# Two large matmul layers by seven block products each, on eight cores, with the stages around them rewritten

## The chip, the cores and the metric

One Trainium2 chip, eight cores in two dies of four. Every core runs the same program on its own sequence of 2048 tokens with its own copy of all weights; the cores exchange nothing. The metric is the device time of the slowest core in microseconds (us). PE is TensorE, DVE VectorE, ACT ScalarE, POOL GpSimd, SP SyncE.

## The reference, cut to what matters

```python
# u: (8, 2048, 4096); one batch item a core, tokens are rows, conv and norms run along the 4096
def attn(u):                                   # an S4 long convolution
    K = s4_kernel(Lambda, p, q, B, Ct, step, 4096)
    y = irfft(rfft(u, n=8192) * rfft(K, n=8192), n=8192)[..., :4096]
    return y + D[0] * u
def ffn(x):
    W_eff = U_top*s_head @ Vh_top + U_tail*S_tail @ Vh_tail + (U_tail_r*S_tail_r)*relu(D) @ R @ Vh_tail_r
    return x @ W_eff.T + bias
x = layernorm(u + attn(u))
x = layernorm(x + ffn(x))
```

## The kernel before, in words

Activations lie with the 4096 features on partitions (32 chunks of 128) and the tokens along the free axis. A core takes its 2048 tokens in two passes of 1024. All matmul operands are bf16, sums are fp32 in PSUM.

The program first makes the convolution kernel (lines 265 to 333 on PE, 474 to 672 on DVE, 769 to 809 on ACT): many small dependent fp32 steps. Then each pass runs these stages:

- The state stage, 16 steps. `HRb` matmuls (L351, L352) and a recurrence `MTb` (L363) make the state `Z`; ACT copies each state out of PSUM (L817). Matmuls against `gw` (L356, L357, L365) sum the mean of the conv output.
- The output stage, 32 chunks. `Gb` and `Ob` matmuls (L402 to L405) make a chunk in PSUM, and DVE makes y from it in two instructions: plus (1+D) u (L701), minus the mean (L704). PE goes three chunks ahead at most (`dX`).
- The rank-4 term: `Vrb` (L412) against y, 64 matmuls with four output rows.
- Layer 1, T1 = S V y: 32 output chunks of 128 rows; two halves of 64 matmuls each (L425), a half per weight tile `W` of 128x2048. ACT scales and stores each (L841). Beside it ACT squares y (L837) and DVE adds the squares up (L712), which gives the variance that scales the rank-4 and bias rows.
- Layer 2, z = y + U T1: the same shape (L459), and for each of 64 output tiles one matmul of six rows (`Qst`, `TDR`, L454) that adds the rank-4 term and the bias in the middle of the tile's sum. DVE adds y to PSUM (L749) and gathers sums for the second norm (L755, L742).

In pass 2 the outputs of pass 1 are read back from DRAM, normalised by DVE beside layer 1 (L720, L722) and stored. The outputs of pass 2 are normalised at the end by DVE (L764, L766) and POOL (L219, L221), with the tokens still along the free axis, so the statistics are first spread over all partitions by four fp32 matmuls against `onesd` (L465, L470).

Weights come as fp32 from DRAM and are cast to bf16 by the DMA that POOL issues (L206): 128 tiles in five buffers in each pass, each issued when the tile five earlier is used up. SP's queue holds all plain DMAs. The order is written out by hand, engine by engine; semaphores tie the engines.

## Time and profile before

| | us |
|---|---|
| median of the runs | 2326.74 |
| lowest run | 2326.61 |
| span of the profiled execution, slowest core | 2324.9 |
| spans of the eight cores | 2320.8 to 2324.9 |

For the profiled execution itself only its span is on record, 2324.9 us from the first to the last instruction on the slowest core, 1.8 us under the median of the runs. Each engine runs its instructions in order. A group's busy time is the sum of its instructions' lengths with overlaps merged; neighbouring matmuls overlap in the pipeline, so the pace of a stream is read from start to start, or from busy time over count, and not from the mean of one. "Issue" is time in which the profile shows nothing that an engine waits for.

### The profile page before, as it was taken

Reading aid. Unit: us, or ns where it says so; the run is one execution under the profiler, and the core shown is the slowest. Engines: PE = TensorE matmul, PEld = TensorE weight load, DVE = VectorE, ACT = ScalarE, POOL = GpSimd, SP = SyncE. Lnnn points to the kernel's source line nnn. Section 1 sums busy time; section 2 is a strip of 40 time slices with the busy share of each in tenths; the row PEclk is TensorE's granted clock in tenths of the full one; section 3 lists DMA queues with packets and bytes.
Section 4 is the critical chain, followed back from the end, with each engine's and each line's share of the span. In section 5 each row is a group of like instructions: output and inputs, shape, how many; then the busy total and the mean of one; then the engine's idle time right before and its main releaser. Section 6 shows DMA issues by size and latency. Waiting matters only on the chain.

```text
span 2324.9 us, 23536 instructions; the slowest of 8 cores (2320.8 to 2324.9 us)
## 1 busy us (share of the span) xinstructions
PE 2109.1 (91%) x9460; PEld 948.7 (41%) x9460; DVE 700.3 (30%) x849; ACT 293.0 (13%) x443; POOL 229.4 (10%) x344
## 2 busy tenths in 40 slices
...
GB/s 171 8 46 0 37 76 79 74 81 73 73 79 81 108 109 109 109 109 109 91 59 0 98 193 189 190 106 77 73 75 71 73 73 73 73 73 73 46 90 199
DMA packets 65081, 204.80 MB, mean 88 GB/s; under 512 B 7239, under 2 KB 7369, under 8 KB 64841
## 3 DMA queue, kind: packets, MB, share of 16 engines
...
## 4 chain that ended last, share of the span: by engine, by line
PE 87%; DVE 7%; issue 5%; ACT 1%; DMA 0%; DVEq 0%; ACTq 0%
PE ps L459 39%; PE ps L425 38%; DVE tmp L701 3%; DVE Z L764 2%; PE ps L454 2%; PE ps L412 1%; PE ps L351 1%; PE ps L356 1%; PE ps L357 1%; PE ps L352 1%; PE ps L365 1%; PE ps L363 0%; PE ps L306 0%; DVE Z L766 0%; DMA B<-cst 0%
## 5 line engine op out<-in xcount | busy, mean ns | idle before, releaser
L459 PE MATMUL ps<-A,W 128*128 128x512 bf16 x2048 | 453.3, 379 | 1.2 <-ACT A L841 1.2
L459 PE MATMUL ps<-B,W 128*128 128x512 bf16 x2048 | 453.3, 379 | 1.1 <-ACT B L841 1.1
L425 PE MATMUL ps<-B,W 128*128 128x512 bf16 x2048 | 442.5, 379 | 0.0
L425 PE MATMUL ps<-A,W 128*128 128x512 bf16 x2048 | 442.5, 379 | 0.0
L425 PEld LDWEIGHTS ps<-A,W 128*128 128x128 bf16 x2048 | 200.2, 98 | 242.4 <-issue 1.4
L425 PEld LDWEIGHTS ps<-B,W 128*128 128x128 bf16 x2048 | 200.2, 98 | 242.4 <-issue 1.4
L459 PEld LDWEIGHTS ps<-A,W 128*128 128x128 bf16 x2048 | 195.1, 98 | 242.5 <-issue 16.2
L459 PEld LDWEIGHTS ps<-B,W 128*128 128x128 bf16 x2048 | 195.0, 98 | 242.5 <-issue 16.1
L749 DVE TENSOR_TENSOR B<-ps,B 128x512 bf16<-128x512 f32 x64 | 44.3, 692 | 445.7 <-PE ps L459 445.7
L749 DVE TENSOR_TENSOR A<-ps,A 128x512 bf16<-128x512 f32 x64 | 44.3, 692 | 445.6 <-PE ps L459 445.6
L206 POOL DMA_DIRECT2D W<-V x128 | 67.6, 530 | 1119.5 <-PE ps L425 985.2
L712 DVE TENSOR_TENSOR mb<-mb,tmp 128x1024 f32<-128x1024 f32 x62 | 75.9, 1224 | 269.1 <-ACT tmp L837 267.6
L206 POOL DMA_DIRECT2D W<-U x128 | 67.5, 528 | 852.2 <-PE ps L459 771.1
L854 ACT ACTIVATE tmp<-B 128x512 f32<-128x512 bf16 x64 | 40.4, 631 | 430.9 <-DVE B L749 430.9
L854 ACT ACTIVATE tmp<-A 128x512 f32<-128x512 bf16 x64 | 40.4, 631 | 430.8 <-DVE A L749 430.8
L841 ACT ACTIVATE A<-ps,Scol 128x512 bf16<-128x512 f32 x64 | 44.0, 687 | 367.9 <-PE ps L425 367.9
L841 ACT ACTIVATE B<-ps,Scol 128x512 bf16<-128x512 f32 x64 | 44.0, 687 | 367.9 <-PE ps L425 367.9
L742 DVE TENSOR_TENSOR accq<-accq,tmp 128x512 f32<-128x512 f32 x128 | 87.3, 682 | 0.0
L725 DVE TENSOR_SCALAR mb<-ps 128x512 f32<-128x512 f32 x4 | 2.8, 692 | 182.0 <-PE ps L433 182.0
L405 PE MATMUL ps<-Z,Ob 128*128 128x512 bf16 x120 | 49.6, 413 | 0.0
L454 PE MATMUL ps<-TDR,Qst 6*128 6x512 bf16 x128 | 49.2, 384 | 0.0
L764 DVE TENSOR_TENSOR Z<-A,accs 128x1024 f32<-128x1024 bf16 x22 | 46.5, 2115 | 2.6 <-ACT accq L859 2.6
...
## 6 DMA issues: line engine op xcount, KB each, us to landing
W<-V POOLq DMA_DIRECT2D x128, 512.0 KB, 6.0
W<-U POOLq DMA_DIRECT2D x128, 512.0 KB, 6.0
OUT<-Z SPq DMA_DIRECT2D x64, 512.0 KB, 3.6
...
B<-tan SPq DMA_DIRECT2D x2, 512.0 KB, 11.6
```

What stands on the lines that cost most here:

```text
L206: g.dma_start(out=W[:, (N % NW) * 2048:(N % NW + 1) * 2048], in_=src[c, :, h * 2048:(h + 1) * 2048]).then_inc(sW[N % NW], 16)
L405: m = t.matmul(o, Ob[:, b * 128:b * 128 + 128], zst(c, tb), start=False, stop=True)
L425: m = t.matmul(bank(2 * (rc % 3) + tb), W[:, w0:w0 + 128], cht(x, 16 * h + i, tb), start=(h == 0 and i == 0), stop=(h == 1 and i == 15), s ...
L454: t.matmul(o, Qst[32 * g:32 * g + 6, (oc % 8) * 128:(oc % 8) * 128 + 128], TDR[32 * g:32 * g + 6, tb * 512:tb * 512 + 512], start=False, s ...
L459: m = t.matmul(o, W[:, w0:w0 + 128], cht(u, 16 * h + i, tb), start=(h == 0 and i == 0), stop=(h == 1 and i == 15), skip_group_check=True)
L701: v.scalar_tensor_tensor(t_, ch(u, k), D1[:, 0:1], ps[k % 3][:, :], OP.mult, OP.add).then_inc(dX, 1)
L712: v.tensor_tensor(mb[:, :], mb[:, :], sq, OP.add).then_inc(dV, 1)
L742: v.tensor_tensor(accq[:, sl], accq[:, sl], tmp[:, (n % 4) * 512:(n % 4) * 512 + 512], OP.add).then_inc(dAq, 1)
L749: v.tensor_tensor(y, bank(2 * ((32 + oc) % 3) + tb), y, OP.add).then_inc(dY, 1)
L764: v.tensor_tensor(tstg[k % 6], ch(A, k), accs[:, :], OP.subtract).then_inc(dS, 1)
L841: s.activation(cht(u, rc, tb), bank(2 * (rc % 3) + tb), AF.Identity, scale=Scol[:, rc:rc + 1]).then_inc(aT1, 1)
L854: s.activation(tmp[:, (n % 4) * 512:(n % 4) * 512 + 512], cht(x, oc, tb), AF.Square).then_inc(aQ, 1)
```

## The change

Both 4096x4096 layers are split into two by two blocks: the weights into A11, A12, A21, A22 (2048x2048), the activations into B11, B12, B21, B22 (2048 features by 512 tokens). In place of eight block products there are seven (P1 to P7), on sums of blocks. DVE makes the weight sums S1 to S4 as bf16, for one row of blocks (128 output rows of each half) at a time: four `tensor_tensor` of 128x2048 for each of 16 rows of each layer and pass, n = 0 to 63. The activation sums T1 to T4 are made once for each layer: beside the conv output stage for layer 1, and at the turn between the layers ("seam") for layer 2. A product is 16 matmuls of 128x128 by 128x512.

Products that share a sum share a PSUM bank, which stays open: P6, then P7, then P4 add up in bank b; P1, then P2 in bank a; P5, then P3 in bank c. Between them ACT copies what stands there into `snap` (s6, m1, s5, s67), and DVE combines these with the finished banks into the four output blocks. Rows i = 1 to 15 of a layer run P6 P1 P5 P7 P2 P3 P4, row 0 runs P1 P3 P2 P6 P5 P7 P4.

The weight buffer has eight tiles: A11, A12 and S4 have one each, the others turn through five (`TURN`). The loads of row n+1 therefore wait for products of row n, and the sums S3, S1, S2 of row n+1 for those loads and for P5 and P7 of row n. Layer 1's outputs don't find room beside its inputs: three of the four blocks go to DRAM (`TS`) and come back at the seam (SP's queue).

Around the layers: (1+D) goes into the diagonal of `Gb`, and minus the mean is added by a matmul of two rows (`neg`, `mrow`), so the conv outputs leave PSUM by plain copies, three on ACT and one on DVE for each of eight steps, with four bf16 sums (T1, T3, T2, T4) on DVE. ACT and DVE share the state copies. The matmuls with few output rows (`gwp`, `Vrp`) go to four 32-column strips of the array with four different outputs, those with few input rows (`neg`, `Qst`) to four 32-row strips. The four matmuls of `Qst` for a row stand together ahead of P4. The second pass's output is turned by matmuls against an identity into token rows, so mean and scale are per-partition numbers, and ACT and DVE evict 16 tiles of 128x1024 each with both applied; POOL computes nothing any more.

The diff, cut to its core ("..." stands for lines left out):

```diff
+FIRST = ("P1", "P3", "P2", "P6", "P5", "P7", "P4")
+LATER = ("P6", "P1", "P5", "P7", "P2", "P3", "P4")
+ROLE = [dict(B11=0, B12=1, B21=2, B22=3, T1=4, T2=5, T3=6, T4=7),
+        dict(B11=0, B12=2, B21=5, B22=6, T1=1, T2=7, T3=3, T4=4)]
+L1_OF = dict(P1="B11", P2="B21", P3="B22", P4="T4", P5="T1", P6="T2", P7="T3")
+L2_OF = dict(P1="T2", P2="T1", P3="B12", P4="T4", P5="T3", P6="B21", P7="B22")
...
+TURN = dict(spare=0, S1=1, S3=2, S2=3, A22=4)
+FIXED = dict(A11=5, A12=6, S4=7)
+WEIGHT = dict(P1="A11", P2="A12", P3="S4", P4="A22", P5="S1", P6="S2", P7="S3")
...
+
...
+        def load_w(n, name):
+            src = IN["V"] if (n // 16) % 2 == 0 else IN["U"]
+            r = n % 16 + (16 if name in ("A21", "A22") else 0)
+            x = 2048 if name in ("A12", "A22") else 0
+            slot = {"A21": wslot(n, "S1")}.get(name, None)
+            o = 2048 * (wslot(n, name) if slot is None else slot)
+            g.dma_start(out=W[:, o:o + 2048], in_=src[r, :, x:x + 2048]).then_inc(sA[name][n % 2], 16)
...
+                g.wait_ge(dW["S4"], n + 1)
+                g.wait_ge(pP, pd(n, "P6"))
+                load_w(n + 1, "A22")
+            if last:
+                for q in range(4):
...
+                for q in range(4):
+                    load_u(1, 1, 0, q)
+                    g.wait_ge(pP, pd(n, "P5"))
...
+            if n in (19, 20, 21, 22):
+                g.wait_ge(dX, SEAM["T4e"])
+                load_u(1, 0, 0, n - 19)
...
+        def strip(o, g):
+            return o[32 * g:32 * g + 32, :]
+
+        def low_rank(n, g, o, start, pos):
+            w = slice(32 * g, 32 * g + 12)
+            return mm(o, Qst[w, pos * 128:pos * 128 + 128], TDR[w, :], start, False)
+
+        def product(n, name, o, first):
+            w = wt_(n, WEIGHT[name])
+            of = (L1_OF if (n // 16) % 2 == 0 else L2_OF)[name]
+            b = ROLE[n // 32][of]
+            for k in range(16):
+                m = mm(o, w[:, k * 128:k * 128 + 128], pc(b, k), first and k == 0, k == 15)
+            m.then_inc(pP, 1)
+
         for p in range(2):
-            u, x = R_[p], R_[1 - p]
...
+                for g in range(4):
+                    mm(strip(M, g), gwp[:, 32 * (g // 2):32 * (g // 2) + 32],
+                       u_(2 * c + g // 2, g % 2), c == 0, False)
...
+                    if st == 0 and h == 0:
+                        t.wait_ge(dM, p + 1)
+                        mm(bank(6), Sel[:, :], msb, True, True).then_inc(pMs, 1)
+                        t.wait_ge(dMr, p + 1)
+                    for g in range(4):
+                        m = mm(bank(4 * h + g), neg[32 * g:32 * g + 2, :], mrow[32 * g:32 * g + 2, :],
+                               False, True)
+                    m.then_inc(pY, 1)
...
+                            for g in range(4):
+                                kk = 16 * (g // 2) + k
+                                m = mm(strip(bank(6), g), Vrp[:, 32 * kk:32 * kk + 32], u_(kk, g % 2),
+                                       k == 0, k == 15)
+                        m.then_inc(pTd, 1)
...
-                        if h == 1:
-                            t.matmul(o, Qst[32 * g:32 * g + 6, (oc % 8) * 128:(oc % 8) * 128 + 128],
-                                     TDR[32 * g:32 * g + 6, tb * 512:tb * 512 + 512], start=False,
-                                     stop=False, skip_group_check=True)
-                        for i in range(16):
-                            w0 = (N % NW) * 2048 + i * 128
-                            m = t.matmul(o, W[:, w0:w0 + 128], cht(u, 16 * h + i, tb),
-                                         start=(h == 0 and i == 0), stop=(h == 1 and i == 15),
-                                         skip_group_check=True)
-                        m.then_inc(pP, 1)
...
+                        if i >= 2:
+                            t.wait_ge(dC21, n - 1)
+                        t.wait_ge(dW["S2"], n + 1)
+                        product(n, "P6", b, l == 0)
...
+                        t.wait_ge(sA["A11"][n % 2], 16 * (n // 2 + 1))
+                        product(n, "P1", a, True)
...
+                        t.wait_ge(dW["S1"], n + 1)
+                        product(n, "P5", c_, True)
+                        t.wait_ge(dW["S3"], n + 1)
+                        t.wait_ge(aS6, n + 1)
+                        product(n, "P7", b, False)
+                        t.wait_ge(sA["A12"][n % 2], 16 * (n // 2 + 1))
+                        t.wait_ge(aM1, n + 1)
+                        product(n, "P2", a, False)
+                        t.wait_ge(dW["S4"], n + 1)
+                        t.wait_ge(aS5, n + 1)
+                        product(n, "P3", c_, False)
...
+                    t.wait_ge(sA["A22"][n % 2], 16 * (n // 2 + 1))
+                    t.wait_ge(aS67, n + 1)
+                    if l:
...
+                        low_rank(n, 0, a, False, i)
+                        if i:
+                            low_rank(n, 1, c_, False, i)
+                        m = low_rank(n, 2, b, True, i)
+                        if i < 15:
+                            m = low_rank(n, 3, b_next, True, i + 1)
+                        m.then_inc(pLR, 1)
...
+                    product(n, "P4", b, l == 0)
...
+            for k in range(8):
+                o = (2 * h + tb) * 512 + j * 128
+                m = mm(ps[v_ % 3][:, 128 * k:128 * k + 128], zkept(k0 + k)[:, o:o + 128], identb,
+                       True, True)
+            m.then_inc(pT, 1)
...
+        def sums_123(n):
+
+            if n:
+                v.wait_ge(pP, pd(n - 1, "P5"))
+            v.wait_ge(sA["A21"][n % 2], 16 * (n // 2 + 1))
+            v.wait_ge(sA["A11"][n % 2], 16 * (n // 2 + 1))
+            v.tensor_tensor(wt_(n, "S3"), wt_(n, "A11"), wt_(n, "S1"), OP.subtract).then_inc(dW["S3"], 1)
+            v.wait_ge(sA["A22"][n % 2], 16 * (n // 2 + 1))
+            v.tensor_tensor(wt_(n, "S1"), wt_(n, "S1"), wt_(n, "A22"), OP.add).then_inc(dW["S1"], 1)
+            if n:
+                v.wait_ge(pP, pd(n - 1, "P7"))
+            v.wait_ge(dW["S1"], n + 1)
+            v.tensor_tensor(wt_(n, "S2"), wt_(n, "S1"), wt_(n, "A11"), OP.subtract).then_inc(dW["S2"], 1)
+
+        def sum_4(n):
+            if n:
+                v.wait_ge(pP, pd(n - 1, "P3"))
+            v.wait_ge(sA["A12"][n % 2], 16 * (n // 2 + 1))
+            v.wait_ge(dW["S2"], n + 1)
+            v.tensor_tensor(wt_(n, "S4"), wt_(n, "A12"), wt_(n, "S2"), OP.subtract).then_inc(dW["S4"], 1)
...
-            for k in range(NCH):
-                t_ = tmp[:, (k % 2) * TOK:(k % 2 + 1) * TOK]
-                v.wait_ge(pX, 32 * p + k + 1)
-                v.scalar_tensor_tensor(t_, ch(u, k), D1[:, 0:1], ps[k % 3][:, :], OP.mult, OP.add
-                                       ).then_inc(dX, 1)
-                v.wait_ge(dX, 32 * p + k + 1)
-                v.tensor_tensor(ch(x, k), t_, mb[:, :], OP.subtract).then_inc(dT, 1)
...
+            for st in range(8):
+                v.wait_ge(pY, 16 * p + 2 * st + 2)
+                v.tensor_copy(both(p, 1, 2 * st + 1), ps[3][:, :].rearrange("p (b x) -> p b x", b=2)
+                              ).then_inc(dYe, 1)
+                v.wait_ge(aY, 24 * p + 3 * st + 3)
+                x = {q: pcs(R[q], 2 * st, 2 * st + 2) for q in R}
+                v.tensor_tensor(x["T1"], x["B12"], x["B11"], OP.subtract).then_inc(dXs, 1)
+                v.wait_ge(dYe, 8 * p + st + 1)
+                v.tensor_tensor(x["T3"], x["B22"], x["B12"], OP.subtract).then_inc(dXs, 1)
+                v.wait_ge(dXs, 32 * p + 4 * st + 1)
+                v.tensor_tensor(x["T2"], x["B22"], x["T1"], OP.subtract).then_inc(dXs, 1)
+                v.wait_ge(dXs, 32 * p + 4 * st + 3)
+                v.tensor_tensor(x["T4"], x["B21"], x["T2"], OP.subtract).then_inc(dXs, 1)
...
+                if i == 15:
+                    for k in range(3):
+                        if k == 0:
+                            v.wait_ge(pP, pd(n, "P7"))
+                        v.wait_ge(sT[0][k], 16 * (p + 1))
+                        v.wait_ge(sT[1][k], 16 * (p + 1))
+                        seam(p, "T1", pcs(R["T3"], 5 * k, 5 * k + 5), pcs(R["B11"], 5 * k, 5 * k + 5),
+                             pcs(R["T2"], 5 * k, 5 * k + 5))
...
+                    c12()
+                if p:
+                    normalise(4 * i + 2)
+                sum_4(n + 1)
...
+            v.tensor_scalar(ost[v_ % 8], ps[v_ % 3][:, :], r[:, tl:tl + 1], nb[:, tl:tl + 1],
+                            OP.mult, OP.add).then_inc(dF, 1)
...
+        def spill_t(p, i):
+            s.wait_ge(aC11, 16 * p + i + 1)
+            s.wait_ge(dC12, 32 * p + i + 1)
+            s.wait_ge(dC21, 32 * p + i + 1)
+            s.dma_start(out=bass.AP(TS, i * 512, [[BLK, 128], [128 * BLK, 3], [1, 512]]),
+                        in_=tsall[i % 2].rearrange("p (j x) -> p j x", j=3)).then_inc(sTs[i % 2], 16)
...
+                    for j, (blk_, name) in enumerate((("T2", "P6"), ("B11", "P1"), ("T1", "P5"))):
+                        s.wait_ge(pP, pd(n, name))
+                        for k in range(3):
+                            s.dma_start(out=pcs(R[blk_], 5 * k, 5 * k + 5),
+                                        in_=TS[j, :, 2560 * k:2560 * k + 2560]
+                                        ).then_inc(sT[j][k], 16)
```

What stands in a row on PE around the end of layer 1 and the first output rows of layer 2 (L425 is layer 1, L459 layer 2, L454 the matmul of six rows), before:

```order
L425 MATMUL ps<-B,W 128x512 x448
L459 MATMUL ps<-A,W 128x512 x32
L454 MATMUL ps<-TDR,Qst 128x512
L459 MATMUL ps<-A,W 128x512 x16
L454 MATMUL ps<-TDR,Qst 128x512
L459 MATMUL ps<-A,W 128x512 x48
```

The same place now (all of PE's matmuls go through a helper on L492; `G,W` are the products):

```order
L492 MATMUL ps<-TDR,bwS 128x512
L492 MATMUL ps<-G,W 128x512 x32
L492 MATMUL ps<-TDR,Qst 128x512 x2
L492 MATMUL ps<-G,W 128x512 x80
L492 MATMUL ps<-TDR,Qst 128x512 x3
L492 MATMUL ps<-G,W 128x512 x112
L492 MATMUL ps<-TDR,Qst 128x512 x4
```

The small matmuls stood alone before every second block of 16; now they stand in fours, once in 112, and the first two stand behind only one product of layer 2.

DVE through layer 1, from the first square to the first outputs of layer 2, before:

```order
L709 COPY mb<-tmp 128x1024
L712 TENSOR_TENSOR mb<-mb,tmp 128x1024 x31
L725 TENSOR_SCALAR mb<-ps 128x512 x2
L731 SCALAR_TENSOR_TENSOR TDR<-tmp,mu,ps 128x512 x2
L733 MEMSET accs 128x1024
L734 TENSOR_SCALAR accq<-mb 128x1024
L749 TENSOR_TENSOR B<-ps,B 128x512
```

DVE in one row of layer 1 now (pass 1, row 13, which has no squares left): output C21 of the row ahead, s6 plus m1, the sums S3, S1, S2 of the next row, s67 plus m1, C22, C12, the sum S4 of the next row.

```order
L1048 SCALAR_TENSOR_TENSOR S<-ps,Scol,snap 128x512
L1056 SCALAR_TENSOR_TENSOR snap<-snap,Scol 128x512
L956 TENSOR_TENSOR W<-W 128x2048
L958 TENSOR_TENSOR W<-W 128x2048
L962 TENSOR_TENSOR W<-W 128x2048
L1082 SCALAR_TENSOR_TENSOR snap<-snap,Scol 128x512
L1095 TENSOR_TENSOR G<-snap 128x512
L1064 SCALAR_TENSOR_TENSOR S<-ps,Scol,snap 128x512
L969 TENSOR_TENSOR W<-W 128x2048
```

Where DVE had one square to add for each output chunk, it now stands in the path of the weights: PE's next row begins with P6, which needs S2 from L962.

DVE at the seam now, from C22 of the last row on (L994 makes the activation sums of layer 2, in pieces of 2560 and 512 columns; L1131 writes `TDR`, which the two `Qst` matmuls above wait for):

```order
L1095 TENSOR_TENSOR G<-snap 128x512
L994 TENSOR_TENSOR G<-G 128x2560 x6
L1064 SCALAR_TENSOR_TENSOR G<-ps,Scol,snap 128x512
L969 TENSOR_TENSOR W<-W 128x2048
L1128 SCALAR_TENSOR_TENSOR TDR<-S,masks,ps 128x512
L1131 SCALAR_TENSOR_TENSOR TDR<-S,masks,TDR 128x512
L1048 SCALAR_TENSOR_TENSOR G<-ps,Scol,snap 128x512
L1134 MEMSET S 128x1024
L1135 TENSOR_SCALAR S<-S 128x1024
L994 TENSOR_TENSOR G<-G 128x512
L994 TENSOR_TENSOR G<-G 128x2560 x3
```

Before, nothing but L725 to L734 stood there; now six activation sums stand ahead of `TDR`.

## Rows read from the trace of the kernel before

**Rows 1.** The page's head and part 1: span, busy time by engine.
```profile
span 2324.9 us, 23536 instructions; the slowest of 8 cores (2320.8 to 2324.9 us)
...
PE 2109.1 (91%) x9460; PEld 948.7 (41%) x9460; DVE 700.3 (30%) x849; ACT 293.0 (13%) x443; POOL 229.4 (10%) x344
```

**Rows 2.** The page's part 4: the chain that ended last, by line.
```profile
PE ps L459 39%; PE ps L425 38%; DVE tmp L701 3%; DVE Z L764 2%; PE ps L454 2%; PE ps L412 1%; PE ps L351 1%; PE ps L356 1%; PE ps L357 1%; PE ps L352 1%; PE ps L365 1%; PE ps L363 0%; PE ps L306 0%; DVE Z L766 0%; DMA B<-cst 0%
```

**Rows 3.** By stage: stretch, length, busy PE, PEld, DVE, ACT, POOL; PEclk; DMA.
```profile
0.00:113.90 113.90, 68.15 (x292) 63.50 (x292) 36.41 (x133) 17.37 (x49) 17.28 (x36) 1.00 0.56 91
113.90:165.60 51.70, 50.73 (x196) 20.86 (x197) 5.40 (x6) 20.19 (x34) 2.64 (x5) 0.97 0.20 30
165.60:240.90 75.30, 42.84 (x159) 14.11 (x157) 71.61 (x61) 0.00 (x0) 0.00 (x0) 0.93 0.08 15
240.90:254.90 14.00, 14.00 (x66) 5.39 (x66) 7.11 (x6) 0.00 (x0) 0.00 (x0) 1.00 0.01 1
254.90:700.60 445.70, 444.53 (x2055) 201.09 (x2055) 42.93 (x38) 77.24 (x99) 33.77 (x64) 1.00 0.44 75
700.60:1170.90 470.30, 469.28 (x2112) 200.82 (x2112) 119.58 (x190) 39.83 (x64) 47.49 (x90) 1.00 0.54 102
1170.90:1213.20 42.30, 42.27 (x188) 19.15 (x189) 5.58 (x8) 18.66 (x33) 3.17 (x6) 1.00 0.47 77
...
2217.50:2324.90 107.40, 5.37 (x8) 2.03 (x8) 97.28 (x53) 2.75 (x3) 60.16 (x20) 0.53 0.39 156
```

**Rows 4.** Groups of matmuls by line and shape (busy, mean of one; idle before).
```profile
L425 PE MATMUL ps<-A,W 128*128 128x512 bf16 x2048 | 442.5, 379 | 0.0
...
L454 PE MATMUL ps<-TDR,Qst 6*128 6x512 bf16 x128 | 49.2, 384 | 0.0
...
L412 PE MATMUL ps<-B,Vrb 128*4 128x512 bf16 x64 | 14.0, 379 | 0.0
```

**Rows 5.** DMA issues by line between 300 and 600 us (KB each, us to landing).
```profile
W<-V POOLq DMA_DIRECT2D x43, 512.0 KB, 5.9
```

**Rows 6.** The same between 1320 and 1420 us.
```profile
OUT<-Z SPq DMA_DIRECT2D x15, 512.0 KB, 4.2
W<-V POOLq DMA_DIRECT2D x14, 512.0 KB, 7.9
```

**Rows 7.** Groups of VectorE and ScalarE work by line and shape.
```profile
L742 DVE TENSOR_TENSOR accq<-accq,tmp 128x512 f32<-128x512 f32 x128 | 87.3, 682 | 0.0
L712 DVE TENSOR_TENSOR mb<-mb,tmp 128x1024 f32<-128x1024 f32 x62 | 75.9, 1224 | 269.1 <-ACT tmp L837 267.6
...
L764 DVE TENSOR_TENSOR Z<-A,accs 128x1024 f32<-128x1024 bf16 x22 | 46.5, 2115 | 2.6 <-ACT accq L859 2.6
...
L749 DVE TENSOR_TENSOR B<-ps,B 128x512 bf16<-128x512 f32 x64 | 44.3, 692 | 445.7 <-PE ps L459 445.7
...
L701 DVE SCALAR_TENSOR_TENSOR tmp<-A,D,ps 128x1024 f32<-128x1024 bf16 x32 | 40.8, 1275 | 0.2 <-PE ps L403 0.2
...
L704 DVE TENSOR_TENSOR B<-tmp,mb 128x1024 bf16<-128x1024 f32 x32 | 39.2, 1225 | 3.3
...
L817 ACT CAST Z<-ps 128x512 bf16<-128x512 f32 x60 | 32.5, 588 | 56.8 <-PE ps L363 51.9 <-PE ps L352 4.9
```

**Rows 8.** The chain in order of time, two pieces of layer 2 (start, length, what).
```profile
707.99 3.56 PE ps L459 x16
711.87 10.47 PE ps L459 x48
```

**Rows 9.** DMA from 2217 us to the end, with GB/s in 40 slices.
```profile
GB/s 0 0 0 0 0 0 194 0 193 196 194 0 170 407 247 147 97 97 0 358 250 363 0 194 0 144 410 244 173 73 121 0 334 252 385 0 194 302 284 194
...
OUT<-Z SPq DMA_DIRECT2D x32, 512.0 KB, 2.8
```

**Rows 10.** The timeline: 16 small fp32 matmuls, two records each (start, length).
```profile
89.89 6.97 PE L315 MATMUL ps<-B 128*128 128x8 f32 x32
```

**Rows 11.** The timeline after the last product: the first store of the tail.
```profile
2232.85 11.29 SPq L258 DMA_DIRECT2D OUT<-Z  x4
```

More of the change, by code:

```diff
@@ new lines, in tensor_program @@
+                    if c < 15:
+                        mm(bank((c % 2) * 2), MTb[:, :], zc(p, c, 0), False, True).then_inc(pZ, 1)
+                    t.wait_ge(dZ, 15 * p + c)
+                    if c < 15:
+                        mm(bank((c % 2) * 2 + 1), MTb[:, :], zc(p, c, 1), False, True).then_inc(pZ, 1)
+                if c and c % 2 == 0:
+                    for g in range(4):
+                        mm(strip(M, g), gwp[:, 64:96], zc(p, c - 1 + g // 2, g % 2), False, False)
+                if c == 15:
+                    for g in range(2):
+                        m = mm(strip(M, g), gwp[:, 64:96], zc(p, c, g), False, True)
+                    m.then_inc(pM, 1)
@@ L463, in tensor_program @@
[L463 to L471 removed]
+                    if c == 3:
+                        t.wait_ge(dAs, 32)
+                        t.wait_ge(dAq, 32)
+                    else:
+                        t.wait_ge(dNs, 2)
```

1143 lines of the change are left out of this document (782 added, 361 removed), and 2 rows, old and new, of the table DV_K.

## The prediction

> **What bounds the kernel now.** I read the page's head first: PE is busy for 2109.1 of 2324.9 us [rows 1]. Then the chain that ended last: 77% of the span is matmuls of the two layers, L459 and L425; next come DVE's L701 and L764 and the six-row matmuls of L454, 3 and 2 and 2% [rows 2]. Then busy time by stage, which is the table to work in [rows 3]. The reader is to see three kinds of stage. In both layers PE is busy for the whole stretch (444.5 of 445.7, 469.3 of 470.3 us), and the idle before L425 is 0.0 [rows 4], so only fewer or cheaper matmuls help there. In the output stage (165.6 to 240.9) DVE is busy for 71.6 of 75.3 us and PE for 42.8: DVE is the bound. In the tail (2217.5 to the end) DVE has 97.3 of 107.4 us. The last wait is thus PE's pace, DVE, and DVE again. Pass 2 repeats the output stage (75.4), the `Vrb` stage (13.9) and the layers (445.7, 469.3); its state stage is shorter, 42.3 against 51.7.
>
> **Products.** A layer and pass is 2048 matmuls; L425's two groups of 2048 take 442.5 us each, so one costs 0.2161 us [rows 4]. A block row of seven products is 112 matmuls, 24.20 us, and 16 rows 387.2 us, 55.3 less than 442.5. The products wait for more than before, so I set one row of layer 1 against its clock, from the start of its first product (3.46 us each):
> - A11 of the next row is asked for when P1 ends, 6.9, and POOL takes 0.5 to issue it. A tile lands 5.9 us after issue, 7.9 beside dense stores and loads [rows 5, 6]: 13.3 to 15.3.
> - Then S3, S1, S2 on DVE. No row shows a `tensor_tensor` of three 16-bit operands in SBUF. The bounds are the fp32 one of as many bytes, 128x1024 at 1.22 us, and twice that length plus, by elements, 2.31 (0.68 for 512 and 1.22 for 1024 columns give 0.0011 us a column [rows 7]). I take 1.22, since 2048 bf16 have exactly that row's bytes. S2 is done at 17 to 19 (by elements 20.2 to 22.2). It is wanted at 24.2.
> - The rest of DVE's row is some five instructions of 0.69 [rows 7] and up to five square adds of 0.68, 6.9; with four sums of 1.22, 11.8 us; pass 2 adds eight of 0.68 for the outputs of pass 1, 17.2 (by elements 21.6). Under 24.2 in each case. Layer 2 has ten of 0.69, four of 1.22 and the sums, 16.7 to 21.0.
>
> So inside a layer DVE and the loads lie beside PE, with 5 us to spare, and a row costs 24.2. What does not hide is row 0. P4 follows P7 in one bank with an ACT copy between, 0.59 [rows 7] and hand-over, 0.9. In layer 1 the next row's S2 stands on DVE behind that copy, two adds, two combinations and three sums, 7.0 after P7, while P4 covers 4.4: 2.6, and 4.0 in pass 2. Layer 1 keeps its 3.2 of other work (445.7 less 442.5): 387.2 + 3.2 + 0.9 + 2.6 = 393.9, and 395.3. Change: -51.8 and -50.4.
>
> **Strips.** A small matmul costs as much as a large one now: `Vrb` takes 13.9 us for 64, 0.217 each [rows 3, 4]. A six-row matmul costs more. Sixteen products take 16 x 0.216 = 3.46, and from the start of one such piece to the next, with one six-row matmul between, it is 711.87 - 707.99 = 3.88 [rows 8]: 0.42, so 0.20 for going to the strip and back. No row has two matmuls in different strips. Bounds for four: 0.217, if they run together, and 0.87, one after another. I take 0.30, near the lower end, since the four read and write different rows or columns of the array and wait for nothing of each other.
>
> The Trainium skill, page "TensorE: Matmul & The Clock Gate", section "Measured speedup vs the span model", reports 3.07 times for four row tiles, which as an estimate makes 0.28 of 0.87. By that the sum would be 3 us lower; no run here shows it yet.
>
> - `Vrb`: 16 fours, 4.8 + 0.4 instead of 13.9. -8.7 a pass.
> - Layer 2's small ones: 64 x 0.42 = 26.9 become 16 x 0.50 = 8.0 (serial 17).
> - State stage: 94 matmuls against `gw` at 0.217, 20.4, become 24 fours, 7.2, and 23 changes of 0.20, 4.6. -8.6 a pass. In pass 2 DVE now makes half of the state copies, and they stand behind the last sums of layer 2 and behind the statistics, where the next `MTb` waits: I put 3 + 3. So -8.6 and -2.6.
> - Output stage: see below.
>
> **The seam.** Layer 1's outputs come back from DRAM in three blocks of 1.97 MB. One lasts 4.8 us at the best 410 GB/s of a slice [rows 9] and 15.7 at 512 KB in 4.2 [rows 6]; with the weights beside it I take 10. From the start of the last row: the first block is asked for at 5, the second lands by 25. DVE has S2 at 19, then two combinations; six sums of 2560 columns at 1.53 run until 31, held by the second block; C12, S4 and two for `TDR` make 35. PE stands behind `TDR` after one product of layer 2, at 24.2 + 3.5 = 27.7: 7 us lost. P6 wants the last sum of B21: 8 us of DVE more, 43, against PE at 35 + 0.5 + 6.9 = 42.4: 1. Pass 2 has two outputs to normalise in between and more transfers: I take 9 and 13, bounds 4 and 27 (by elements). Layer 2: 387.2 + 8.0 + 11 + 1.8 (copy in row 0, and hand-over into row 1) = 408, -61.5 on average, twice.
>
> **Output stage.** DVE's 32 x (1.28 + 1.23) [rows 7] go. A step now is PE 20 x 0.217 + 2 x (0.30 + 0.20) = 5.3; ACT three copies at twice 0.59, 3.5; DVE one copy of 1.28 and four bf16 sums at 0.68, 4.0 (by elements 6.2). PE is the bound, 8 x 5.3 = 42.7. The mean's way (DVE copy, fp32 matmul, ACT copy, DVE) stands ahead of the first `neg`, and in pass 1 four weight sums stand ahead of it on DVE: I add 5 and 1. -27.6 and -31.6.
>
> **Tail.** Before, DVE and POOL hold each other up: L764 takes 2.12 us, where an fp32 instruction of that size takes 1.22 [rows 7]. POOL's part goes. Now: last output, sums and squares 6, 16 tiny fp32 matmuls 7.0 [rows 10], statistics 3, the first eviction 1.4 (twice 0.69): first store at 17.4; before it was 15.4 after the last product [rows 11]. The pairs of evictions take 16 x 1.4 = 22. Then 16.78 MB must leave: 41 us at 410 GB/s, 86 at the 194 that most slices show [rows 9], where DVE sets the pace. Eight buffers keep stores queued, so I take 370, 45, and 5.6 for landing and uneven ends: 68, -39.4. Bounds 58 and 105. The 256 matmuls that turn the tiles cost 14 to 55 us and lie beside the stores.
>
> **Sum.** Start +0.6 (four small DVE instructions more ahead of PE); state -8.6 and -2.6; output -27.6 and -31.6; `Vrb` -17.4; layer 1 -51.8 and -50.4; layer 2 -123.0; tail -39.4. Together -351.8: 2324.9 - 351.8 = 1973.1 of span, and 1.8 around it, 1975 us.
>
> **Rivals.**
> A, strips in series. For: no row shows two at once. Against: nothing ties the four. There are 24 fours a pass in the state stage and 16 each in `Vrb`, `Qst` and `neg`, 144 in all; 0.57 more each is 82: 2057.
>
> B, DVE by elements. For: DVE's rows of this operation go by elements, and L749, with one bf16 input and a bf16 output, gains nothing [rows 7]. Against: bytes in and out are half. It adds 16 to each seam, 7 to each output stage, 3.3 to each layer-1 row 0, 2 to each layer-2 row 0 and 4 at the start: 61, 2036.
>
> The Trainium skill, page "VectorE: DVE Perf Modes", section "The perf-mode tier table", states two elements a cycle for this case, 1224 ns for 2048 columns. By that it is 1975 and B falls; no run here shows it.
>
> C, slower than before: the weights set the pace. The loads of a row wait for products and the sums for the loads, so a row cannot be shorter than 6.9 + 0.5 + landing + three sums. With sums of 1.22 it decides from a landing of 13 us (10 by elements); at 18.6 the whole gain is gone; at 20 a row is 31.1, 64 x 6.9 = 442 more, 2417. For: four tiles in 24.2 us where there were four in 27.9 (445.7 over 16), spills on top. Against: 7.9 us at the busiest.
>
> D, the tail stays at 105, and PE waits at more of its new semaphores than I see, 1 us a block row: 37 + 64 more, 2076.
>
> **Chances.** Forecast 60, A 17, B 12, C 3, D 8 of 100. The range takes in A and B and D and my lower bounds (seam 4, tail 58, fours at 0.22 with no change cost): 1925 to 2080. A measurement of this kernel can tell about 2% from no change; faster by more than that 0.95, within 0.02, slower 0.03.
>
> **What would show it.** Products at 0.216 with no idle in block rows 2 to 15; idle on PE of 7 to 11 us behind `TDR` at each seam; a weight sum at 1.2 us; four `Vrp` matmuls in 0.3 us; output stages of 43 to 48 us; first tail store 17 us after the last product, then 45 us of stores. PE idle ahead of P6 in every block row would make it wrong, by C.

## The result and the profile after

The changed kernel takes 2036.3 us, median, against 2326.6: a ratio of 0.8754, with a 95% interval of 0.8741 to 0.8768. The forecast was 1975 (1925 to 2080). The gain is 290 us and not 352, and the 61 us between them are what the experiments are about. Runs in which one die's clock fell are left out of all ratios.

The profiled execution of the changed kernel, its page's head, PE's busy time and the chain that ended last (for [rows 1, 2]):

```profile
span 2032.6 us, 25766 instructions; the slowest of 8 cores (2023.1 to 2032.6 us)
PE 1851.6 (91%) x8846; PEld 855.9 (42%) x8846; DVE 1109.5 (55%) x1415; ACT 430.2 (21%) x638; POOL 152.9 (8%) x293
PE ps L492 80%; DMA W<-V 3%; DMA G<-TS 2%; DMA OUT<-W 1%; DMA TS<-S 1%; DMA W<-U 1%; PE ps L455 0%; DVE W L958 0%; PE ps L461 0%; PE ps L456 0%; PE ps L464 0%; PE ps L454 0%; DMA G<-cst 0%; DVE W L962 0%; DVE G L994 0%
```

PE's share is as before, but in the chain there is now a tenth of DMA where there was almost none. By stage (for [rows 3]; stretch, length, busy PE, PEld, DVE, ACT, POOL, granted clock, DMA share, GB/s): start, state, output, layer 1 (with `Vrp`), layer 2 of pass 1; a gap; state, output, layer 1, layer 2 of pass 2; tail:

```profile
0.00:113.25 113.25, 68.16 (x292) 63.53 (x293) 36.97 (x136) 17.13 (x48) 11.94 (x26) 1.00 0.70 119
113.25:154.46 41.21, 40.81 (x198) 11.88 (x198) 13.83 (x20) 10.74 (x19) 0.00 (x0) 0.96 0.00 1
154.46:206.82 52.36, 45.36 (x224) 16.55 (x223) 33.09 (x43) 24.10 (x25) 0.00 (x0) 0.90 0.42 141
206.82:606.40 399.58, 394.40 (x1862) 178.03 (x1863) 172.96 (x212) 90.58 (x147) 33.25 (x63) 1.00 0.59 106
606.40:1024.08 417.68, 396.98 (x1857) 176.05 (x1855) 254.71 (x281) 69.68 (x94) 42.27 (x80) 0.98 0.69 136
1024.08:1060.05 35.97, 0.00 (x2) 0.03 (x2) 9.19 (x12) 1.11 (x2) 0.53 (x1) 0.57 1.00 167
1060.05:1096.03 35.98, 34.33 (x191) 10.90 (x191) 18.91 (x24) 9.79 (x16) 0.00 (x0) 0.96 0.04 15
1096.03:1142.59 46.56, 43.29 (x225) 16.35 (x224) 28.95 (x39) 24.59 (x26) 0.00 (x0) 0.96 0.49 158
1142.59:1542.35 399.76, 394.41 (x1861) 177.85 (x1861) 251.41 (x336) 92.09 (x149) 33.26 (x63) 1.00 0.76 164
1542.35:1965.83 423.48, 400.68 (x1856) 177.00 (x1856) 261.88 (x291) 69.79 (x95) 31.66 (x60) 0.97 0.62 138
1965.83:2032.60 66.77, 33.15 (x289) 27.73 (x288) 27.58 (x25) 20.64 (x19) 0.00 (x0) 0.62 0.74 252
```

Against before, each change beside the one forecast (the 64 `Vrp` matmuls, 3.64 us, are taken out of layer 1; the gap belongs to the state stage of pass 2):

| stage | before | after | change | forecast |
|---|---|---|---|---|
| start | 113.9 | 113.25 | -0.6 | +0.6 |
| state, pass 1 | 51.7 | 41.2 | -10.5 | -8.6 |
| output, pass 1 | 75.3 | 52.4 | -22.9 | -27.6 |
| `Vrb`, two passes | 27.9 | 7.3 | -20.6 | -17.4 |
| layer 1, pass 1 and 2 | 445.7, 445.7 | 395.9, 396.1 | -49.8, -49.6 | -51.8, -50.4 |
| layer 2, pass 1 and 2 | 470.3, 469.3 | 417.7, 423.5 | -52.6, -45.8 | -61.5, -61.5 |
| gap and state, pass 2 | 42.3 | 72.0 | +29.7 | -2.6 |
| output, pass 2 | 75.4 | 46.6 | -28.8 | -31.6 |
| tail | 107.4 | 66.8 | -40.6 | -39.4 |

The miss is at borders: 32.3 us where pass 2 begins, 24.6 in the two layers 2, 7.5 in the output stages; the other rows together are 4.9 better than forecast. PE's waits name the places (waiting instruction, what it waited for, us in all, times, longest):

```profile
PE ps L492 <- DVE S L1174: 36.0, 1, 36.0
PE ps L492 <- DVE TDR L1131: 34.0, 2, 18.1
PE ps L492 <- DVE W L962: 12.1, 4, 4.0
PE ps L492 <- DVE snap L1015: 3.7, 1, 3.7
PE ps L492 <- DMA G<-TS: 3.6, 1, 3.6
```

**Start of pass 2.** PE needs the last output of pass 1 (L1174, `write_z21` of row 31) before it may use the banks again. DVE's timeline there (start, length, in brackets the idle before and what ended it), and POOL's queue:

```profile
1015.70 0.69 DVE L1194 TENSOR_TENSOR snap<-snap,S 128x512 f32<-128x512 f32 x1 [7.72 <-DMA S<-YD]
1030.47 1.22 DVE L956 TENSOR_TENSOR W<-W 128x2048 bf16<-128x2048 bf16 x1 [14.07 <-DMA W<-V]
1057.97 1.23 DVE L969 TENSOR_TENSOR W<-W 128x2048 bf16<-128x2048 bf16 x1 [20.01 <-DMA W<-V]
1059.11 0.69 DVE L1174 TENSOR_TENSOR S<-ps,snap 128x512 bf16<-128x512 f32 x1
```

```profile
1003.99 2.12 POOL L261 DMA_DIRECT2D G<-u  x4
1006.92 0.53 POOL L271 DMA_DIRECT2D W<-V  x1 [0.81 <-PE ps L492]
1007.44 0.55 POOL L261 DMA_DIRECT2D G<-u  x1
1010.38 3.71 POOL L261 DMA_DIRECT2D G<-u  x7 [2.39 <-PE ps L492]
1017.28 0.53 POOL L271 DMA_DIRECT2D W<-V  x1 [3.20 <-PE ps L492]
```

Row 31's last output could be written at 1024.1, when P4 ends. It stands on DVE behind S4 of row 32 (L969), whose tile A12 was asked for at 1017.28, behind twelve loads of u, and landed 40 us later.

**The seam.** SP's and then DVE's and PE's rows in pass 1:

```profile
583.15 0.36 SPq L328 DMA_DIRECT2D TS<-S  x1
592.92 6.46 SPq L364 DMA_DIRECT2D G<-TS  x9
```

```profile
610.24 1.49 DVE L994 TENSOR_TENSOR G<-G 128x2560 bf16<-128x2560 bf16 x1 [6.72 <-DMA G<-TS]
615.91 1.49 DVE L994 TENSOR_TENSOR G<-G 128x2560 bf16<-128x2560 bf16 x1 [4.19 <-DMA G<-TS]
618.77 5.69 DVE L994 TENSOR_TENSOR G<-G 128x2560 bf16<-128x2560 bf16 x4 [1.36 <-DMA G<-TS]
627.02 0.75 DVE L1131 SCALAR_TENSOR_TENSOR TDR<-S,masks,TDR 128x512 bf16<-128x512 f32 x1
```

```profile
628.14 0.61 PE L492 MATMUL ps<-TDR,Qst 12*128 12x512 bf16 x2 [18.14 <-DVE TDR L1131]
```

The last row begins at 582.2. Its first reload is issued 10.7 us later and not 5, because all nine wait for row 14's store to land. The second block is complete at 618.8, 36.6 after the start of the row (25 in the forecast), and `TDR` stands on DVE behind the sums that wait for it. The forecast's other pieces hold: from there the last four of the six sums, C12, S4 and `TDR` take 9.0 us (10 forecast).

Prices that were in doubt: a weight sum, and 64 matmuls on four strips.

```profile
L956 DVE TENSOR_TENSOR W<-W 128x2048 bf16<-128x2048 bf16 x64 | 78.4, 1225 | 232.2 <-DMA W<-V 134.3
```

```profile
210.36 3.64 PE L492 MATMUL ps<-G,bwS 128*32 128x512 bf16 x64
```

### The profile page after: what moved, and what is told of

Read it like the earlier page. It is cut to its first block, busy times and chain, and to the rows that moved or that the text cites. A ratio compares the mean times of both kernels' runs of the same rounds, so it can differ in the third digit from the quotient of the medians.

```text
span 2032.6 us, 25766 instructions; the slowest of 8 cores (2023.1 to 2032.6 us)
## 1 busy us (share of the span) xinstructions
PE 1851.6 (91%) x8846; PEld 855.9 (42%) x8846; DVE 1109.5 (55%) x1415; ACT 430.2 (21%) x638; POOL 152.9 (8%) x293
## 4 chain that ended last, share of the span: by engine, by line
PE 83%; DMA 9%; DVE 4%; issue 2%; ACT 1%; SPq 0%; DVEq 0%; ACTq 0%; POOL 0%; POOLq 0%
PE ps L492 80%; DMA W<-V 3%; DMA G<-TS 2%; DMA OUT<-W 1%; DMA TS<-S 1%; DMA W<-U 1%; PE ps L455 0%; DVE W L958 0%; PE ps L461 0%; PE ps L456 0%; PE ps L464 0%; PE ps L454 0%; DMA G<-cst 0%; DVE W L962 0%; DVE G L994 0%
## 5 line engine op out<-in xcount | busy, mean ns | idle before, releaser
L492 PE MATMUL ps<-G,W 128*128 128x512 bf16 x7168 | 1566.8, 381 | 21.5 <-DVE W L962 12.1
L492 PEld LDWEIGHTS ps<-G,W 128*128 128x128 bf16 x7168 | 700.5, 98 | 878.6 <-issue 50.5
L956 DVE TENSOR_TENSOR W<-W 128x2048 bf16<-128x2048 bf16 x64 | 78.4, 1225 | 232.2 <-DMA W<-V 134.3
L1390 ACT ACTIVATE S<-S 128x1024 f32<-128x1024 bf16 x56 | 59.2, 1058 | 341.5 <-DVE S L1203 249.2
L969 DVE TENSOR_TENSOR W<-W 128x2048 bf16<-128x2048 bf16 x64 | 78.2, 1222 | 82.6 <-DMA W<-V 47.6
L991 DVE TENSOR_TENSOR S<-S 128x512 f32<-128x512 f32 x124 | 84.9, 685 | 42.7 <-ACT S L1334 42.6
L1334 ACT ACTIVATE S<-G 128x512 f32<-128x512 bf16 x128 | 79.9, 624 | 53.9 <-DVE S L991 53.9
L962 DVE TENSOR_TENSOR W<-W 128x2048 bf16<-128x2048 bf16 x64 | 78.4, 1225 | 7.0 <-DVE W L958 0.5
L1168 DVE TENSOR_TENSOR S<-S 128x1024 f32<-128x1024 f32 x64 | 78.2, 1222 | 3.3
L958 DVE TENSOR_TENSOR W<-W 128x2048 bf16<-128x2048 bf16 x64 | 78.0, 1218 | 0.0
L492 PE MATMUL ps<-G,HRb 128*128 128x512 bf16 x120 | 34.6, 416 | 39.4 <-DVE S L1174 36.0
L492 PE MATMUL ps<-G,Gb 128*128 128x512 bf16 x192 | 64.3, 395 | 0.0
L1318 ACT CAST G<-ps 128x1024 bf16<-128x1024 f32 x48 | 47.0, 1014 | 40.0 <-PE ps L492 40.0
L979 DVE TENSOR_TENSOR S<-S 128x512 f32<-128x512 bf16 x64 | 43.9, 685 | 18.3 <-DMA S<-ZD 18.2
L994 DVE TENSOR_TENSOR G<-G 128x2560 bf16<-128x2560 bf16 (+1 forms) x32 | 37.2, 1219 | 25.6 <-DMA G<-TS 25.3
L981 DVE TENSOR_TENSOR S<-S 128x512 f32<-128x512 f32 x64 | 44.3, 692 | 6.7
```

Source lines behind the costliest of these rows:

```text
L492: return t.matmul(o, w, x, start=start, stop=stop, skip_group_check=True)
L956: v.tensor_tensor(wt_(n, "S3"), wt_(n, "A11"), wt_(n, "S1"), OP.subtract).then_inc(dW["S3"], 1)
L958: v.tensor_tensor(wt_(n, "S1"), wt_(n, "S1"), wt_(n, "A22"), OP.add).then_inc(dW["S1"], 1)
L962: v.tensor_tensor(wt_(n, "S2"), wt_(n, "S1"), wt_(n, "A11"), OP.subtract).then_inc(dW["S2"], 1)
L969: v.tensor_tensor(wt_(n, "S4"), wt_(n, "A12"), wt_(n, "S2"), OP.subtract).then_inc(dW["S4"], 1)
L981: v.tensor_tensor(zout[u % 2], zout[u % 2], accq[:, sl], OP.mult).then_inc(dN, 1)
```

## The experiments

Each run was timed against the kernel before on its own chip. The last column sets its ratio against the changed kernel's 0.8754, times 2326.6 us; it is the one to compare by.

| run | us, median | ratio to before (95%) | against the changed kernel |
|---|---|---|---|
| e1_defer | 2017.5 | 0.8655 (0.8629 to 0.8680) | -23 |
| e2_poolw | 2012.9 | 0.8635 (0.8617 to 0.8652) | -28 |
| e3_seam | 2025.8 | 0.8688 (0.8668 to 0.8708) | -15 |
| e4_onestrip | 2129.2 | 0.9136 (0.9111 to 0.9161) | +89 |
| e5_all | 1980.9 | 0.8511 (0.8497 to 0.8525) | -57 |
| e6_row0 | 2030.5 | 0.8727 (0.8713 to 0.8742) | -6 |
| e7_tail24 | 2032.6 | 0.8738 (0.8725 to 0.8751) | -4 |
| e8_third | 2018.3 | 0.8674 (0.8661 to 0.8686) | -19 |
| e9_early | 1975.8 | 0.8493 (0.8477 to 0.8508) | -61 |
| e10_best | 1971.2 | 0.8473 (0.8459 to 0.8486) | -65 |
| e11_twice | 2119.1 | 0.8978 (0.8910 to 0.9046) | +52 (36 to 68) |

**e1_defer and e2_poolw: whose order makes the wait of pass 2.** The first changes DVE's program, the second POOL's.

```diff
-                    if n < 63:
+                    if n not in (31, 63):
                         sums_123(n + 1)          # and sum_4 alike
...
-            if p == 0:
-                sums_123(0)
-                sum_4(0)
+            sums_123(32 * p)
+            sum_4(32 * p)
             v.wait_ge(pM, p + 1)
```

> The four weight sums of block row 32 (the first of pass 2) no longer stand on VectorE inside the last row of pass 1, but behind the state copies of pass 2, as they do in pass 1. Transfers keep their order. Theory (the last output of pass 1, write_z21 of row 31, stands on VectorE behind sums whose weights lie in GpSimd's queue behind the loads of u): the idle of 36.0 us on PE ahead of pass 2 shrinks to the 2 us that the last sum takes, and what is then late is u itself, whose last loads landed near 1056 us: span shorter by 25 to 34 us, 2002 to 2011. Rival (u sets the start of pass 2 anyway, the sums only end at the same time): less than 6 us, and PE waits for the loads of u instead.

```diff
-            if last:                              # n == 31
-                (4 loads of u)
             ... load_w(n + 1, "A11")
-            if last:
-                (8 loads of u)
             ... load_w(n + 1, "A12")
+            if last:
+                (12 loads of u)
```

> Only GpSimd's queue is changed: the weights A11 and A12 of block row 32 are asked for ahead of the twelve loads of u for pass 2 instead of between and behind them; all twelve loads of u then wait for P2 of row 31. VectorE's order stays. Theory (queue order): VectorE has the weights some 8 us after they are asked for, the last output of row 31 is written 2 us after P4, and the 36.0 us go, but u starts 13 us later (1017.8 instead of 1004.0) and at 165 GB/s its 6.3 MB take 38 us: the state stage of pass 2 ends near 1062 instead of 1096, waiting for u on the way, so 25 to 34 us less, like the run before it. Rival (u sets the start anyway): the later u makes the kernel slower than the changed one by up to 13 us.

Both orders are needed for the wait, and undoing either takes most of it away. PE's first matmuls of pass 2 in e1_defer, and then in e2_poolw:

```profile
1023.54 1.02 PE L492 MATMUL ps<-G,HRb 128*128 128x512 bf16 x4 [1.12 <-DVE S L1173]
```

```profile
1030.05 1.72 PE L490 MATMUL ps<-G,HRb 128*128 128x512 bf16 x4 [4.65 <-DMA G<-u]
```

From the end of row 31 to layer 1 it is 90.7 us there and 87.5 in e2_poolw, against 118.5. That is 28 and 31 us. e2_poolw waits 7.5 us for u and no more, so the rival (u sets the start anyway) falls. In e1_defer the mean of pass 2 now waits behind the four sums as in pass 1 (7.5 for both against 3.7), which is part of its shortfall; and on its slowest core the granted clock was 0.94 to 0.98 in most of layer 1 of pass 2, 10 us that no order explains. On cores 4 to 7 (core 5 had a clock of 1.00 from 1140 to 1500 us) the median span fell by 30.1 us (2028.6 to 1998.5), inside the 25 to 34 expected.

**e3_seam and e8_third: what the seam waits for.** In DVE's last row of layer 1:

```diff
-  T1a T1b T1c, T2a T2b T2c, c12(), sum_4(n + 1), TDR (2), write_c21(n), ..., T1e, T3 (4), T2e
+  c12(), TDR (2), write_c21(n), sum_4(n + 1), T1a T2a T1b T2b T1c T2c, T1e, T2e, T3 (4), ...
```

> At the seam between the layers VectorE does C12, TDR, the last C21 and S4 ahead of the six sums T1 and T2 (which wait for the blocks that come back from DRAM) instead of behind them, T2's pieces follow T1's at once, and T2e stands ahead of T3. Theory (order on VectorE): the 18.1 and 15.8 us of idle on PE behind TDR go, P6 starts near 623 instead of 636 us, 10 to 13 us less at each seam, 20 to 26 us together: 2010 to 2016. Rival (the return of the blocks from DRAM sets the seam: P2 and P6 wait for it wherever TDR stands): under 8 us, with the same idle now ahead of P2 or P6.

```diff
-                        for k in range(3):
+                        for k in (2,):
                             s.dma_start(out=pcs(R[blk_], 5 * k, 5 * k + 5), ...
```

> The third run (C12, TDR and S4 ahead of the seam's sums), and of the three blocks that come back from DRAM at each seam only the last third of each is loaded; the other two thirds keep old data, so the values are wrong. Theory (what is left of the seam in the third run is the return of the blocks, 2.0 in pass 1 and 2.7 and 8.5 us in pass 2 on PE, and in part the landing of A12 beside them, 5.8): the waits for the blocks go and A12 lands sooner: 12 to 18 us less than the third run, 2008 to 2014. Rival (the blocks are not what is waited for, the sums on VectorE are): within 4 us of the third run's 2025.8.

The edit of e3_seam also puts DVE's clean-up (L1134, L1135 of the changed kernel) and, in pass 2, the last two outputs to normalise behind the activation sums.

In e3_seam nothing waits behind `TDR`, and the gain is 15 and not 20 to 26: PE then waits for S4, 5.8 us, because A12 lands late beside the blocks, and for the blocks, 13.2 us in three places. P3 and P2 in pass 1 and P2 in pass 2:

```profile
616.47 5.36 PE L492 MATMUL ps<-G,W 128*128 128x512 bf16 x16 [5.83 <-DVE W L969]
623.85 14.44 PE L492 MATMUL ps<-G,W 128*128 128x512 bf16 x64 [2.02 <-DMA G<-TS]
...
1562.78 15.31 PE L492 MATMUL ps<-G,W 128*128 128x512 bf16 x64 [8.45 <-DMA G<-TS]
```

P6 stands one product behind P2 and starts near 627.7 and 1567.5. In e8_third the waits for the blocks are gone, and these rows begin with P6:

```profile
618.20 10.52 PE L492 MATMUL ps<-G,W 128*128 128x512 bf16 x48 [1.27 <-DVE G L994]
...
1545.63 10.52 PE L492 MATMUL ps<-G,W 128*128 128x512 bf16 x48 [2.79 <-DVE G L994]
```

Counted from the end of layer 1, P6 starts after 12.2 and 15.1 us there, against 21.0 and 23.5 in e3_seam. Still only some 3 us are left by the ratio, and the two intervals overlap, because the next wait, for S2 ahead of layer 2's second row, grew:

```profile
640.67 19.60 PE L492 MATMUL ps<-G,W 128*128 128x512 bf16 x84 [7.11 <-DVE W L962]
...
1575.63 22.34 PE L492 MATMUL ps<-G,W 128*128 128x512 bf16 x96 [12.72 <-DVE W L962]
```

These waits were 4.3 and 3.2 in e3_seam, so that this row begins 6.1 us sooner in pass 1 but 3.0 us later in pass 2, counted in the same way. Its S2 stands on DVE behind an addition that waits for the conv output from DRAM (5.4 us of idle before L1196 in pass 1, 10.0 in pass 2), and SP asks for that only when DVE has done its clean-up. Neither expectation of e8_third was right: the rival's number came out (within 4 us), but not its reason. The blocks are waited for, and most of what their absence gives is given back by the next row.

**e4_onestrip: do the strips run side by side.**

```diff
-            return o[32 * g:32 * g + 32, :]
+            return o[0:32, :]                     # save the first set of a pass
-            w = slice(32 * g, 32 * g + 12)
+            w = slice(0, 12)
-  neg[32 * g:32 * g + 2, :], mrow[32 * g:32 * g + 2, :]
+  neg[0:2, :], mrow[0:2, :]
```

> The small matmuls keep their number, widths and operand sizes, but all four of each set go to the first strip of the array: the output rows 0 to 31 for the Vrp and gwp ones (save the first set of each pass), the operand rows from 0 for neg, and for the low-rank ones. The values of the other strips are thus left out or wrong. Theory (the four run side by side because they lie in four strips): a set of four takes 0.87 us instead of the 0.23 that 64 Vrp matmuls in 3.64 us show, and some 140 sets cost 0.64 more each: 90 us, 2126. Rival (they are cheap because they are narrow or short, wherever they lie): 0 to 5 us.

+89 us for some 140 sets of four, 0.64 each, as expected. A set of `neg` goes from 0.32 us, start to next start, to 0.97, and the 64 `Vrp` matmuls from 3.64 us to 14.0. Rival A of the forecast had put 82 us on this; the rival here (narrowness makes them cheap) falls. In the `Vrp` and `gwp` sets the four now also write the same rows of PSUM, a cause that this run does not tell apart from the strip; for `neg` and the low-rank ones only the operand rows change.

**e6_row0 and e7_tail24: two small places.** In the first row of a layer, and in the tail:

```diff
+                if i == 0:
+                    g.wait_ge(pP, pd(n, "P1"))
+                    load_w(n + 1, "A11")
+                    g.wait_ge(pP, pd(n, "P2"))
+                    load_w(n + 1, "A12")
                 g.wait_ge(pP, pd(n, "P6"))
                 load_w(n + 1, "A22")
```

> Only GpSimd's queue in the first row of each layer: A11 and A12 of row 1 are asked for when P1 and P2 have ended, ahead of A22, which must wait for P6, instead of behind it. Theory (PE's four waits for S2 at row 1, 12.1 us together, hang on three loads that are issued within 1.6 us and land together some 8.4 to 10.7 us later): A22 lands alone, S3 is done before, and S2 stands in time: 8 to 12 us less. Rival (the landing of A22 alone is what counts): 0 to 5 us, only S3's 1.2 us a row.

```diff
-    ost = [W[...] for k in range(8)]
+    ost = [W[...] for k in range(8)] + [G[...] for q in ("T1", "B12", "B22", "T4") for k in range(4)]
```

> The tail's output tiles get 24 buffers in place of 8 (blocks of G that no one reads any more). Nothing else is changed. The stores of the tail ran from 1982.1 to the end at 2032.6, 50.5 us for 16.78 MB, 332 GB/s, each landing 9.9 us after issue, and the evictions waited 38 us for buffers. Theory 1 (the transfer itself is the limit): evictions end early, stores queue longer, the end moves by less than 2 us. Theory 2 (8 buffers of 0.52 MB over 9.9 us plus an eviction are the limit): stores go nearer to the 410 GB/s of the best slice, 41 us, up to 9 us less.

```profile
PE ps L497 <- DVE W L967: 6.5, 2, 3.9
```

In e6_row0 5.6 of the 12.1 us of waits for S2 are gone: the two of layer 2, 1.7 and 2.4, and 1.5 of the 4.0 in layer 1 of pass 1. The two of layer 1 remain, 2.5 and 3.9: DVE's own queue, with no idle ahead of its sums, which is what the forecast had worked out for them (2.6 and 4.0). The 6 us by the ratio lie between the two expectations, and the interval just touches the changed kernel's. In e7_tail24 the interval overlaps the changed kernel's, so 4 us stays unclear. The evictions ended at 2002 and not 2022, and the stores still ran 50 us at mostly 330 to 370 GB/s: more buffers did not make the transfer faster.

**e5_all, e9_early, e10_best: the version without those waits.** e5_all joins e1_defer, e3_seam and e6_row0 and lets the mean of the output stage pass the weight sums on DVE. e9_early adds on SP:

```diff
-                    s.wait_ge(sTs[0], 16 * 8 * (p + 1))       # all 15 rows landed
+                    s.wait_ge(sTs[0], 16 * (8 * p + 7))       # row 14 may be on its way
                     s.wait_ge(sTs[1], 16 * 7 * (p + 1))
-   T2 k = 0, 1, 2; B11 k = 0, 1, 2; T1 k = 0, 1, 2
+   T2 k = 0, 1; B11 k = 0, 1; (row 14 landed) T2 k = 2; B11 k = 2; T1 k = 0, 1, 2
```

e10_best adds the 24 buffers, and `yst` (the kept conv output) of row 16 is asked for right behind those blocks.

> Four reorderings together, nothing left out: the weight sums of row 32 behind the state stage (the first run), C12, TDR and S4 ahead of the seam's sums (the third run), the sums of rows 0 and 32 behind the mean's way of the output stage instead of ahead of it, and in the first row of each layer the loads of A11 and A12 ahead of that of A22. Theory (the waits that the prediction missed are orders of queues and each is paid on PE alone): the gains add up: 23 and 15 us by the two runs, 3.7 a pass for the mean, 12.1 for the waits of row 1 on S2 (their sum on PE), together 58: 1975 to 1983. Rival (what idles less is given back, by a lower granted clock such as the 0.94 to 0.98 that one die showed in layer 1 of pass 2 in the first run, or by the next wait): 1990 to 2000.

> The fifth run (e5, the four reorderings) with one change on SyncE: at the seam the first two thirds of the blocks T2 and B11, whose rows 0 to 9 were stored long before, are asked for as soon as P6 and P1 of the last row have read the blocks, and only the last third waits for the landing of row 14's store. Theory (PE's 7.1 us in pass 1 and 10.3 and 4.5 us in pass 2 behind the returning blocks hang on that landing, 9.6 us after its issue): the blocks return up to 6 us sooner, 8 to 12 us less, 1969 to 1973. Rival (the 5.9 MB and the weights beside them are limited by the rate of the transfer, some 230 GB/s): under 4 us.

> The run before it, and 24 output buffers in the tail (the seventh run, 3.7 us by its ratio), and the first row of the kept conv output asked for ahead of the seam's clean-up on VectorE, which e8 showed as the next wait once the blocks return early. Theory: 3 to 4 us by the tail and 0 to 4 us at the two seams: 4 to 8 us below the run before it. Rival: the tail alone, 3 us.

e5_all came to 1980.9, inside what the sum of its parts had said, so its rival (given back) falls. e9_early brought 4 us by the ratio, less than the 8 to 12 expected and about what its rival (the rate of the transfer) had said: asked for sooner, the blocks still held PE for 18.2 us (21.9 before). e10_best, the best kernel of this study, brought 5 more. Each of these two steps lies within overlapping intervals; only the 9 us of both together are clear. What e10_best still waits for is the return of the blocks:

```profile
PE ps L509 <- DMA G<-TS: 23.1, 2, 12.6
```

**e11_twice: how much DVE has to spare in a row.** S3, S2 and S4 are each made twice.

> The changed kernel with the weight sums S3, S2 and S4 of every row made twice on VectorE, 3 x 1.22 us more a row, the work of the kernel unchanged. Theory (the prediction's: inside a layer VectorE and the loads lie beside PE, the trace after shows S2 done 5.3 us before P6 wants it): the 60 rows inside layers hide it, and it shows where S2 or S4 is waited for: four times 2.6 at row 1, some 1.3 to 2.6 at each seam, 4 at the start of the output stage of pass 1, 1.3 at the start of pass 2, together 15 to 22 us, 2051 to 2058. Rival (VectorE sets the pace of a row): 2.6 us in each of 60 rows, 150 us or more.

The runs compared lie from 2077 to 2106: 36 to 68 us above the changed kernel by the ratio, more than the 15 to 22 expected and well under the rival's 150. In the profiled execution cores 0 to 3, at a granted clock of 0.96 as in the changed kernel, had spans of 2052.5 to 2068.0, 22 to 37 us longer than the same cores there. In four stretches inside the layers, 1210 us together, PE of core 1 was busy for

```profile
sum 1210.00, PE 1206.32 PEld 541.09 DVE 882.92 ACT 253.29 POOL 106.08; mean PE 301.58 PEld 135.27 DVE 220.73 ACT 63.32 POOL 26.52
```

against 1210.0 in the changed kernel, with 169 us more on DVE. So the rival (DVE sets the pace, 150 us) falls; core 1 lost 3.7 us and two of its neighbours 6 and 10, in waits for S2, so the 2.4 us that two sums more put ahead of S2 are near the end of what some rows have to spare.

## Why the prediction was right and where it was wrong

**Products and rows: right.** Layers 1 came to 395.9 and 396.1 (393.9 and 395.3 forecast). PE had no idle inside block rows 2 to 15. In row 7 of pass 1 the next row's S2 was done at 405.1, and that row began at 240.2 + 7 x 24.3 = 410.3: the 5 us to spare. Rival C (weights set the pace) did not come about.

**Weight sums: right in the price.** 1.225 us each. By the Trainium skill, page "VectorE: DVE Perf Modes", section "The perf-mode tier table", 2048 columns take 1224 ns; the trace agrees. Bytes, my reason, are not shown to set it: L704, which writes bf16, takes 1.225 us, and L712, all fp32, 1.224 for as many columns. Rival B's time, 2036, is what was measured, but for another reason.

**Strips: right that they run together, too dear.** A set of four takes 0.23 (3.64 over 16) and 0.32 with the change, and I had 0.50. The Trainium skill, page "TensorE: Matmul & The Clock Gate", section "Measured speedup vs the span model", has 3.07 times for four row tiles. The row strips of `neg` agree, 0.97 us in one strip over 0.32 in four, 3.0; the column strips of `Vrp` gain 14.0 over 3.64, 3.8.

**Tail: right.** 66.8 (68 forecast): first store 16.3 us after the last product (17.4), then 50.5 of stores. So rival D, with a tail of 105 and a wait in each block row, did not come about either. One reading was off: the 2.12 us of L764 were a mean of about 1.22 where POOL computed nothing beside it and 3.15 to 3.35 where it did, save for the first.

**Output stages: right in the steps, 7.5 us short at their ends.** A step takes 5.2 us (5.3). I had added 5 for the mean's way in pass 1 and 1 in pass 2. In pass 1 it cost 3.7 and 1.7 us of idle and 2.1 of the fp32 matmul, and then came 5.4 us in which matmuls followed each other at 0.43 instead of 0.216, and at the end of the stage 1.6 for the last eviction. With the mean ahead of the sums, in e5_all, layer 1 begins at 199.9 instead of 206.8.

**Start of pass 2: the step that failed.** I had put "3 + 3" there for waits behind the sums and the statistics; it was 36.0. I had written out the queues of an ordinary row only. In row 31 POOL's queue holds twelve loads of u, 512 KB each, which the weights of row 32 stand behind, and DVE's in-order queue carries that lateness to an output that has nothing to do with the weights. e1_defer and e2_poolw show each half.

**The seam: right wait, wrong size.** I had found `TDR` behind the sums, and 7 to 11 us of idle; it was 18.1 in pass 1 and 15.8 in pass 2, 19.5 with P1's wait for the blocks. The return of the blocks was mis-sized: it was asked for 10.7 us into the row and not 5, as row 14's store must land first, and two blocks took 25.9 us where I had 20. My sum had no term for the clock after a wait: in pass 1 the 80 matmuls behind it took 19.6 us, and 80 at the start of layer 1 17.4. In pass 2 such stretches follow three waits, with a granted clock of 0.50 to 0.72 at their start, and cost some 6 us: 6.2 and 5.3 for 16 matmuls that take 3.6 elsewhere, and 19.0 for 80. My sum for layer 2 also had a slip: 408 is 61.8 below the mean of 470.3 and 469.3, not 61.5.

With both orders and some smaller ones changed the kernel takes 1971 us (e10_best). That this is near the 1975 forecast is in part luck: e10_best saves things that the forecast had priced in, such as the mean's wait behind the sums, and still has 23.1 us of waits for the blocks.
